# Merging the stages ahead of the tgt norm into one block, with a radix-4 scan and an inverse transform by four batches

**Profiler page.** The page is one execution under the profiler, slowest core; times in us unless marked ns, Lnnn a source line. Parts: engine busy times, 40 slices in busy tenths (PEclk is TensorE's granted clock), DMA queues, the critical chain, the costliest instruction groups (busy, mean ns, idle before and its releaser), DMA issues. The chain is left out here.

```text
span 2035.8 us, 80053 instructions
## 1 busy us (share of the span) xinstructions
PE 1791.7 (88%) x32939; PEld 1336.4 (66%) x32939; DVE 1632.6 (80%) x3093; ACT 1141.5 (56%) x1991; POOL 1326.3 (65%) x2376
## 2 busy tenths in 40 slices
PE   1418894689999999989999999999999999999995
PEld 0204663467777777767777677777777776777773
DVE  4273655688898889898888988889888989888863
ACT  0401333456666666666666666666666675666652
POOL 0110001788877877878787878787878787878750
PEclk9755998799999999999999999999999999999997
DMA  3000001232222332222322224222232222322210
GB/s 93 11 0 0 1 1 31 62 102 70 60 67 63 84 83 62 64 68 70 96 64 62 66 62 110 62 67 66 60 98 73 62 67 58 76 69 67 62 46 21
DMA packets 117748, 122.73 MB, mean 60 GB/s; under 512 B 51880, under 2 KB 67336, under 8 KB 117256
## 3 DMA queue, kind: packets, MB, share of 16 engines
q1 hardware_dynamic: 117384, 117.60, 23.1%
HBM read 22.07 MB, written 1.05 MB: 11 GB/s over the span
## 5 line engine op out<-in xcount | busy, mean ns | idle before, releaser
L378 POOL TENSOR_TENSOR rotated<-times_cos,times_sin 128x512 f32<-128x512 f32 x384 | 489.4, 1280 | 53.8 <-DVE times_sin L828 53.4
L386 POOL TENSOR_TENSOR rotated<-rotated,inv_norm 128x512 f32<-128x512 f32 x384 | 395.1, 1045 | 7.5
L825 DVE TENSOR_TENSOR times_cos<-bank,rotary_tables 128x512 f32<-128x512 f32 x384 | 261.3, 680 | 135.6 <-ACT squares L459 88.6
L605 PE MATMUL bank<-w_hi,xs_hi 128*128 128x512 f32 x576 | 286.5, 497 | 41.6 <-DVE xs_lo L814 20.0
L459 ACT ACTIVATE squares<-bank 128x512 f32<-128x512 f32 x384 | 229.3, 597 | 147.9 <-PE bank L607 142.9
L828 DVE TENSOR_TENSOR times_sin<-bank,rotary_tables 128x512 f32<-128x512 f32 x384 | 261.1, 680 | 0.0
L830 DVE TENSOR_REDUCE sum_squares<-squares 128x8 f32<-128x512 f32 x384 | 259.4, 675 | 0.0
L614 PE MATMUL bank<-ident,rotated 128*128 128x128 f32 x1536 | 242.5, 281 | 6.0 <-ACT qT L477 0.8
L477 ACT ACTIVATE qT<-bank 128x512 f32<-128x512 f32 x192 | 114.8, 598 | 225.9 <-PE bank L614 225.9
L606 PE MATMUL bank<-w_lo,xs_hi 128*128 128x512 f32 x576 | 230.1, 399 | 0.0
L607 PE MATMUL bank<-w_hi,xs_lo 128*128 128x512 f32 x576 | 229.7, 399 | 0.0
(11 more groups left out here) (259 smaller groups left out, 3566.0 us busy)
## 6 DMA issues: line engine op xcount, KB each, us to landing
v_windows<-v_tokens SPq DMA_DIRECT2D x1440, 64.0 KB
w_stage<-in_Wqkv_dram SPq DMA_DIRECT2D x36, 256.0 KB, 3.5
w_o<-in_Wo_dram SPq DMA_DIRECT2D x6, 512.0 KB, 4.3
ctx_tok<-in_ctx_dram SPq DMA_DIRECT2D x8, 256.0 KB, 7.2
w<-in_W_dram SPq DMA_DIRECT2D x6, 341.0 KB
x_tok<-in_x_dram SPq DMA_DIRECT2D x8, 128.0 KB, 2.5
mrow<-in_mask_dram SPq DMA_DIRECT2D x1, 1024.0 KB, 6.5
out_dram<-y_tok SPq DMA_DIRECT2D x8, 128.0 KB, 1.8
```

The lines of the kernel that those rows point to most:

```text
L378: nc.gpsimd.tensor_tensor(U[:, f // 4, f % 4, :], tc[:, f % 2, :], ts[:, f % 2, :], ALU.add).then_inc(added.sem, 1)
L386: nc.gpsimd.tensor_tensor(v, v, r, ALU.mult).then_inc(scaled.sem, 1)
L605: nc.tensor.matmul(out, xh[u % 2][:, tok], wh[:, c, :], start=True, stop=False)
L825: nc.vector.tensor_tensor(tc[:, f % 2, :].rearrange("p (h d) -> p h d", d=DH), Dk[k % 2][:, :].rearrange("p (h d) -> p h d", d=DH), cos, A ...
```

**Starting point.**

| what | before |
|---|---|
| time, median of 3 runs (lowest, highest) | 2037.47 us (2032.98, 2042.03) |
| the profiled execution: its time, its span | 2037.56 us, 2035.8 us |
| share of the span busy: TensorE, VectorE, ScalarE, GpSimd | 88%, 80%, 56%, 65% |
| TensorE busy in 100 to 140 us of the span | 0 us of 40 |
| VectorE busy in 100 to 110, 110 to 120, 120 to 140 us | 9.90, 9.59, 19.00 us |
| TensorE busy in 140 to 160 us | 15.86 us of 20 |
| granted clock, 0 to 70 us; 100 to 160 us | 1.00; 0.50 |

**Task.**

```python
# x: (8, 256, 128); ctx: (8, 256, 256); mask: (8, 256); 32 states
x0 = layernorm(x)                        # the first norm, no weights
xn = layernorm(x0) * ln_w + ln_b         # the second norm, inside the layer
a = sigmoid(log_gamma) * tanh(xn @ Wa.T + Wa_b)
a_hat = fft(a)                           # over the 32 states
mag = maximum(abs(a_hat), 1e-8)
a_hat = a_hat * sigmoid(2.0 * (1.0 - mag))
u_hat = fft(xn @ WB.T + WB_b)
_, h_hat = associative_scan(lambda c1, c2: (c1[0] * c2[0], c2[0] * c1[1] + c2[1]), (a_hat, u_hat), axis=1)
h = real(ifft(h_hat))
y = h @ WC.T + WC_b + D_skip * x0
x = x + y
# then: tgt norm, cross attention with ctx and mask, out norm,
# and six layers of windowed attention and a gated feed-forward part
```

**Modification.** One function `front` replaces `load_constants`, `recurrence_inputs` and `recurrence`. The loads of x are first on the SyncE queue, then the transform tables, the broadcast mask, the remaining weights and ctx; what the first projections need is loaded from ScalarE's queue. Both norms use one set of statistics: with variance v, the first scale is 1/sqrt(v + eps) and the combined second one 1/sqrt(v (1 + eps) + eps²). TensorE turns batch b + 1 before it projects batch b. The factor gamma goes into the instructions behind the DFT. The mask planes are finished on VectorE and no longer on GpSimd, and the constants for later stages are turned and copied while the gate is computed. The scan is a tree of radix 4, up and down again. The inverse transform has four batches on 128 output partitions at a time, and the output projection works on slices of 32 rows. `D_skip * x0` is added to x ahead of the scan.

The diff, cut to its core:

```diff
+RADIX = 4
+SPANS = [RADIX ** k for k in range(4)]
-            for dst, src in loads:
-                sp.dma_start(dst, src, allow_slow_non_contiguous=True).then_inc(loaded, 16)
+            for b in range(B):
+                sp.dma_start(xt[:, b * NT:(b + 1) * NT, :], ap["x"][b].rearrange("(t p) d -> p t d", p=P)).then_inc(x_loaded[b], 16)
+            for dst, name in dft_tabs:
+                sp.dma_start(dst[tuple([slice(None)] * len(dst.shape))], ap[name]).then_inc(dft_loaded, 16)
...
+            for dst, src in later:
+                sp.dma_start(dst, src, allow_slow_non_contiguous=True).then_inc(later_loaded, 16)
...
+            turn(0)
+            for b in range(B):
+                if b + 1 < B:
+                    turn(b + 1)
+                project(b)
...
-            for src, dst, done in ((xt, xi, normed[0]), (xi, xn, normed[1])):
-                for n in range(N):
...
-                    ins = nc.vector.bn_stats(st[:, n, :], src[:, n, :])
+            link(nc.vector.tensor_scalar(vv[:, 0:N], mv[:, :, 1], 0.0, EPS, ALU.max, ALU.add))
+            link(nc.vector.tensor_scalar(vv[:, N:2 * N], mv[:, :, 1], 0.0, 1.0 + EPS, ALU.max, ALU.mult))
+            link(nc.vector.tensor_scalar(vv[:, N:2 * N], vv[:, N:2 * N], EPS * EPS, None, ALU.add))
+            newton(nc, dve, chain, rv[:, :], vv[:, :], rt[:, :], rv[:, :].bitcast(I32), vv[:, :].bitcast(I32))
...
+            dve.wait_ge(later_loaded, LATER)
+            nc.vector.scalar_tensor_tensor(XRf, XIf, bufs["D_skip"], XRf, ALU.mult, ALU.add).then_inc(base, 1)
+            dve.wait_ge(masks, 2)
+            nc.vector.tensor_scalar(bufs["mrow"], bufs["mrow"], 0.0, None, ALU.is_equal).then_inc(masked, 1)
+            dve.wait_ge(masked, 1)
+            nc.vector.scalar_tensor_tensor(bufs["mask_k"], bufs["mrow"], bufs["is_mask_row"], bufs["mask_k"], ALU.mult, ALU.add).then_inc(masked, 1)
...
-            for d in LEVELS:
...
-                for tt, plane in ((t1, 0), (t2, 1)):
-                    chain.link(dve, nc.vector.tensor_tensor(tt[:, pl, 0:n], M[:, pl, 0:n],
-                                                            M[:, plane, d:].unsqueeze(1).broadcast_to([P, np_, n]), ALU.mult))
...
+            def combine(dst, src, pl, shape):
+                n = pl.stop - pl.start
+                size = shape[0] * shape[1]
+                tmp = [t[:, pl, 0:size].rearrange("p c (g k) -> p c g k", k=shape[1]) for t in (t1, t2, t3)]
+                for a, tt in ((0, tmp[0]), (1, tmp[1])):
+                    scan.link(dve, nc.vector.tensor_tensor(tt, src, dst[:, a, :, :].unsqueeze(1).broadcast_to([P, n] + shape), ALU.mult))
+                scan.link(dve, nc.vector.tensor_tensor(tmp[2][:, 0::2], tmp[0][:, 0::2], tmp[1][:, 1::2], ALU.subtract))
+                scan.link(dve, nc.vector.tensor_tensor(tmp[2][:, 1::2], tmp[0][:, 1::2], tmp[1][:, 0::2], ALU.add))
+                if n == 4:
+                    scan.link(dve, nc.vector.tensor_copy(dst[:, 0:2, :, :], tmp[2][:, 0:2]))
+                scan.link(dve, nc.vector.tensor_tensor(dst[:, 2:4, :, :], dst[:, 2:4, :, :], tmp[2][:, n - 2:n], ALU.add))
+
+            levels = [M[:, :, s - 1::s].rearrange("p c (g k) -> p c g k", k=RADIX) for s in SPANS]
+            for v in levels:
+                g = v.shape[2]
+                pl = slice(0, 4) if g > 1 else slice(2, 4)
+                for k in range(1, RADIX):
+                    combine(v[:, :, :, k:k + 1], v[:, pl, :, k - 1:k], pl, [g, 1])
+            for v in levels[-2::-1]:
+                g = v.shape[2]
+                combine(v[:, :, 1:g, 0:RADIX - 1], v[:, 2:4, 0:g - 1, RADIX - 1:RADIX].broadcast_to([P, 2, g - 1, RADIX - 1]), slice(2, 4),
+                        [g - 1, RADIX - 1])
...
-            for b in range(B):
-                o = bank[3 + b // 2][0:ST, (b % 2) * T:(b % 2 + 1) * T]
-                nc.tensor.matmul(o, gre[:, b, :], M[:, 2, :], start=True, stop=False)
-                nc.tensor.matmul(o, gim[:, b, :], M[:, 3, :], start=False, stop=False)
-                mm = nc.tensor.matmul(o, grr[:, b, :], HR[:, :], start=False, stop=True)
...
+            for g in range(NQ):
+                o, four = bank[3 + g][:, 0:T], slice(g * QUAD, (g + 1) * QUAD)
+                nc.tensor.matmul(o, gre[:, four, :].rearrange("p b n -> p (b n)"), M[:, 2, :], start=True, stop=False)
+                nc.tensor.matmul(o, gim[:, four, :].rearrange("p b n -> p (b n)"), M[:, 3, :], start=False, stop=False)
+                nc.tensor.matmul(o, grr[:, four, :].rearrange("p b n -> p (b n)"), HR[:, :], start=False, stop=True).then_inc(inv, 1)
...
+                for q in range(QUAD):
+                    rows = slice(q * ST, (q + 1) * ST)
+                    mm = nc.tensor.matmul(y_bank(g, q)[:, 0:T], wc["t"][rows, :], hT[g][rows, :], start=True, stop=True)
```

More of the change, by code:

```diff
@@ L97, in rsqrt, with newton @@
     chain.link(dve, nc.vector.tensor_scalar(x, x, floor, add, ALU.max, ALU.add))
+    newton(nc, dve, chain, y, x, t, y_int, x_int)
+def newton(nc, dve, chain, y, x, t, y_int, x_int):
     chain.link(dve, nc.vector.tensor_scalar(y_int, x_int, -0.5, RSQRT_MAGIC, ALU.mult, ALU.add))
@@ L996, in column, with front, y_bank @@
     return v.rearrange("(p a) -> p a", a=1)
-def load_constants(nc, bufs, bank, sem, ap):
+def front(nc, sb, sem, ap, bank, bufs, XR):
+    N, R2, NQ = B * NT, 2 * B, B // QUAD
     ident, identb, wa, wb, wc, wsrc, wtgt, wout = (bufs[k] for k in "ident identb wa wb wc wsrc wtgt wout".split())
[L1002 to L1009, removed]
+    xt, xi, xn = sb("x_tok", [P, N, D]), sb("xin_tok", [P, N, D]), sb("xn_tok", [P, N, D])
+    XI = sb("x_in", [P, B, T])
+    xnT = [sb(f"xnT_{z}", [P, T]) for z in range(2)]
+    aS, uS = sb("a_states", [P, NQ, T]), sb("u_states", [P, NQ, T])
+    st, mv = sb("st1", [P, N, 6]), sb("mv1", [P, N, 2])
+    vv, rv, rt = sb("var_both", [P, 2 * N]), sb("rstd_both", [P, 2 * N]), sb("rt1", [P, 2 * N])
+    fre, fim, frr = sb("dft_re", [P, NQ, P]), sb("dft_im", [P, NQ, P]), sb("dft_real", [P, NQ, R2])
+    gre, gim, grr = sb("idft_re", [P, B, ST]), sb("idft_im", [P, B, ST]), sb("idft_real", [R2, B, ST])
+    M = sb("a_u_planes", [P, 4, T])
+    R = sb("a_u_real", [R2, 2, T])
+    HR = sb("h_real", [R2, T])
+    sqm, mag, gate = sb("sq_mag", [P, 2, T]), sb("mag", [P, T]), sb("gate", [P, T])
+    mag_r, gate_r = sb("mag_r", [R2, T]), sb("gate_r", [R2, T])
+    t1, t2, t3 = (sb(n, [P, 4, T // 4 * 3]) for n in ("scan_t1", "scan_t2", "scan_t3"))
+    hT = [sb(f"hT{g}", [P, T]) for g in range(NQ)]
+    gam, warm = sb("gamma", [P, 1]), sb("sqrt_warm", [P, 1])
+    XRf, XIf = XR.rearrange("p b t -> p (b t)"), XI[:, :, :].rearrange("p b t -> p (b t)")
+    dft_tabs = [(fre, "c_dft_re"), (fim, "c_dft_im"), (frr, "c_dft_real"), (gre, "c_idft_re"), (gim, "c_idft_im"), (grr, "c_idft_real")]
+    first = [(wa["raw"], ap["Wa_w"]), (wb["raw"], ap["WB_w"])] + bufs["first_cols"]
+    later = [(bufs["mask16"], ap["mask"].rearrange("b (t p) -> (b t) p", p=P)),
+             (wsrc["raw"], ap["W_src"].rearrange("(a p) f -> p a f", p=P)), (wtgt["raw"], ap["W_tgt"]), (wout["raw"], ap["W_out"])]
+    later += [(wc["raw"][:, q, :], ap["WC_w"]) for q in range(QUAD)] + bufs["later_cols"]
+    LATER = 16 * (len(later) + len(bufs["plane_cols"]))
+    x_loaded = [sem(f"x_loaded{b}") for b in range(B)]
+    first_loaded, later_loaded, dft_loaded = sem("first_loaded"), sem("later_loaded"), sem("dft_loaded")
+    early, made, cleared, marked = sem("bias_planes_cleared"), sem("c_made"), sem("planes_cleared"), sem("plane_marks_made")
+    w_turned, w_kept, c_turned, c_kept = sem("in_weights_turned"), sem("in_weights_kept"), sem("c_turned"), sem("c_kept")
+    gam_exp = sem("gamma_exp")
+    chain, gchain = Chain(sem("chain_front"), 0, bufs["passed"]), Chain(sem("chain_gate"))
+    scan = Chain(sem("chain_scan"))
+    xi_made, xn_made, xi_kept = Count(sem("f_xin_made"), NT), Count(sem("f_xn_made"), NT), Count(sem("xinT_kept"), 1)
+    turned, xT_kept, proj, au = Count(sem("x_turned"), 1), Count(sem("xT_kept"), 2), Count(sem("au_done"), 1), Count(sem("au_kept"), 2)
+    masks, masked, base = sem("mask_planes_begun"), sem("mask_planes_made"), sem("residual_begun")
+    dft, achain, hs, inv, hk, yd = sem("dft_done"), sem("chain_gate_act"), sem("h_done"), sem("idft_done"), sem("hT_kept"), sem("y_done")
+    def y_bank(g, q):
+        return bank[((0, 1, 2, 5), (6, 7, 3, 4))[g][q]]
@@ L1044, in _ @@
         def _(pe):
-            pe.wait_ge(loaded, ALL_LOADED)
             pe.wait_ge(made, 2)
-            nc.tensor.transpose(bank[0][:, 0:ST], wa["raw"], ident[0:ST, 0:ST])
-            nc.tensor.transpose(bank[0][:, ST:2 * ST], wb["raw"], ident[0:ST, 0:ST])
-            nc.tensor.transpose(bank[0][:, P:2 * P], wtgt["raw"], ident)
+            pe.wait_ge(first_loaded, 16 * len(first))
+            nc.tensor.transpose(bank[6][:, 0:ST], wa["raw"], ident[0:ST, 0:ST])
```

(184 more changed lines are left out.)

146 lines of the change are left out of this document (30 added, 116 removed).

**Forecast.** The prediction took one serial chain up to the tgt norm, 176.2 us, as the bound. Savings of 45 + 2 + 20.5 + 16 = 83.5 us from 2037.5 gave 1954; it predicted 1955 us, range 1944 to 1970.

**Effect.** The kernel now needs 4.5% less time.

The changed kernel takes 1946.06 us in the median of 4 runs (1939.41 to 1948.48); the kernel before took 2037.18 us in 4. The ratio is 0.9545 with a 95% interval of 0.9523 to 0.9566, so it is about 91 us faster. The profiled spans are 1946.3 and 2035.8 us.

The account below looks back on a forecast made before the run.

Parts of the forecast that it names:

- time saved there arrives at the end: Ahead of the tgt norm: the blocks form one serial chain, so any saving there should shift the end by as much.
- Until the DFT: Stretch from the start to the DFT: it should shorten by 45 us, with the DFT starting near 33 instead of 77.95.
- an earlier issue of x: Ahead of the DFT: x issued at about 0.7 instead of 22.05 us, minus 21.
- one set of statistics for both norms: Ahead of the DFT: TensorE's 9.72 us wait for the second norm's statistics and reciprocal root goes, minus 9.
- a shorter round for each batch: Batch loop ahead of the DFT: from 3.2 to 2.2 us a batch by turning the next batch early, minus 8.
- no wait for the transform tables: Just ahead of the DFT: the wait for tables goes, minus 6.75 us.
- DFT and gate: Stretch from the DFT to the scan: from 22.8 to 21 us, minus 2, the scan starting near 54.
- doubt that the mask work might hold VectorE up: DFT and gate: mask work filling VectorE's waits may delay it; no separate size given.
- The scan: Scan stage: from 43.4 to 22.7 us with 84 combining operations at 0.27 us in the mean, minus 20.5.
- The severalfold price of strided access: VectorE, the strongest way to end slower: strided access costs several times contiguous; with late loads, front 190 us, whole 2050.
- Inverse and output: From the scan to the tgt norm: 32 us down to about 16, with 48 matmul halves becoming 12, minus 16.
- then the same output columns: Output projection, within inverse and output: output columns stay the same after the 12 inverse matmul halves; no separate size given.

**Why the prediction was right.**

**The outcome's main cause.** The kernel became about 91 us faster because all that precedes the tgt norm is one serial chain of about 176 us in which no later work runs, and the change cut it to 84: by 46.5 us up to the DFT, 5.5 to the scan, 18.8 in the scan and 21.1 behind it. The start of the norm moved by 91.9 us, the span by 89.5 and the median by 91. Saying that time saved there arrives at the end was right.

**Until the DFT** the forecast was 45 us and the traces give 46.5. The prediction's steps were an earlier issue of x, one set of statistics for both norms, a shorter round for each batch and no wait for the transform tables. The largest piece is the issue of x, 22.05 to 0.72 us: with x put behind the other loads again, 13.7 us later, the norm came 13.3 us later. The time from issue to the first usable transpose of the second norm fell from 23.5 to 12.9 us; the second set of statistics had kept TensorE idle for 9.72. No run put that set back alone, and two other traces with the old first stages had this time at 21.7 and 21.8 us, so its worth of some 9 to 11 us is read from traces only. The loop over batches was forecast at 2.2 us a batch and took 2.2 (17.8 us for eight); with each batch turned only after the one before it was projected, all eight took 27.9. The wait for the tables, 6.75 us, is gone; loading them earlier in the kernel before took 4.35 us of it away.

**DFT and gate** were forecast at 2 us and gave 5.5: this term was mis-sized. The forecast counted instructions only. It did not see that the DFT began at a granted clock of 0.50 in the kernel before, after TensorE had waited 6.75 us, and took 8.6 us, while it runs at 1.00 throughout now and takes 5.8. In two other traces with the old first stages, one with a wait of 6.89 and one of 2.40 us, it also began at half clock and took 7.0 and 7.2, so between 1.2 and 2.7 us of the gain are the clock. Nor did it see that the short scan of the real frequencies took 2.93 us beside GpSimd and takes 0.68 alone. Its doubt that the mask work might hold VectorE up was right by a little: the magnitude begins 1.7 us after the DFT's end, 0.9 before the change.

**The scan** was forecast at 20.5 us and gave 18.8, but for a reason that was only part of the truth. The forecast took all of the old scan's 43.4 us for the scan's own price and gave the whole saving to the tree. With the old scan put back into the changed kernel it takes 35.9 us, so the tree is worth 11.3; the other 7.5 are two operations that had stood still while GpSimd made the mask planes; with that work held back in the kernel before they fell from 3.70 and 4.60 to 0.42 us. That the term came near is in part luck, for the forecast of this stage did not count that the change also takes GpSimd's work away. The tree is also dearer than forecast, 24.6 us instead of 22.7: a product of 256 elements read with a step of four costs 0.61 us and not the 0.43 of a contiguous one, which on the six such products makes 1.1 us. The severalfold price of strided access that the prediction feared did not appear. The first row is a contiguous pair in the kernel before; the others, from the changed kernel, are of the first combining step and the last one of the way up:

```profile
141.90 0.89 DVE L1292 TENSOR_TENSOR scan_t<-a_u_planes 128x256 f32<-128x256 f32 x2
```

```profile
48.76 1.22 DVE L1294 TENSOR_TENSOR scan_t<-a_u_planes 128x256 f32<-128x256 f32 x2
50.01 0.29 DVE L1295 TENSOR_TENSOR scan_t<-scan_t 128x128 f32<-128x128 f32 x1
...
50.98 0.38 DVE L1299 TENSOR_TENSOR a_u_planes<-a_u_planes,scan_t 128x128 f32<-128x128 f32 x1
...
67.05 0.36 DVE L1294 TENSOR_TENSOR scan_t<-a_u_planes 128x2 f32<-128x2 f32 x2
67.44 0.16 DVE L1295 TENSOR_TENSOR scan_t<-scan_t 128x1 f32<-128x1 f32 x1
```

At the top of the tree the operations have one or two elements and still take 0.16 us each.

**Inverse and output** were forecast at 16 us and gave 21.1, the largest miss. The inverse transform did as foreseen: a quarter of the matmuls, each at about half a microsecond, and from its start to the projection's 5.2 us instead of 22.7. No run put the old inverse back alone; this is read from the two traces. The step that was mis-sized was that the output projection would cost "then the same output columns": the columns are the same, but four slices of 32 rows are worked on side by side, so the projection takes about 2.9 us and not 7.2. With all 16 matmuls on one slice it took 7.03 us and the norm started 4.1 us later. The rest, 0.8 us, is that the projection begins while the last matmuls of the inverse still run.

So three terms came out short by 10.1 us together, one long by 1.7, and the sum missed by 8.4 us: 1955 was forecast and 1946 measured, inside the range of 1944 to 1970 but near its fast end.

**What to carry to other kernels.**

Where stages run one after the other, look for what starts the chain and what is queued ahead of it, and compare the start of the next unchanged stage in both traces, not the totals. Before crediting a faster algorithm, ask of each old instruction whether it ran at its own price: here 7.5 of 18.8 us of the scan were another engine's doing, and holding back its work by a single wait showed it. Small products whose contraction is short can share TensorE if each is given a row slice of its own.

**What the runs showed that was not expected.**

TensorE matmuls of one shape (128x256, projected to 32 states) took 1.06 us a pair at 16.3 us and 0.62 at 19.3 in the changed kernel, while the granted clock reads 1.00 over both; the kernel before shows the same, 1.06 at 46.9 and 0.62 at 51.0 us. So a granted clock of 1.00 ahead of the first burst can't be taken at its word; what the clock really was there stays open.

A shift of some microseconds in the front doesn't arrive unchanged at the end. In eight traced kernels with the same instructions there, the stretch from the cross attention's first matmul to the layers' took 162.9 us where its first 3.2 us were at half clock and 167.3 where its first 12.7 were.

The length of an unchanged stage can also differ between executions: in the kernels with the old first stages the DFT, begun at half clock each time, took 8.6, 7.2 and 7.0 us. A difference of 1.4 us in one pair of traces proves little.
